# Delta rule of a decoder kernel: straight code, three terms moved off TensorE, and a new order on all engines

### What does this kernel compute?

```python
def step(carry, ins):
    s, mem = carry
    qt, kt, vt, dt, at, bt = ins
    ...
    alpha = jax.nn.sigmoid(at + asp * spike)
    beta = jax.nn.sigmoid(bt[..., None] + jnp.sum(spike * bsp, -1, keepdims=True))
    active = (jnp.sum(jnp.abs(spike), -1, keepdims=True) > 0).astype(qt.dtype)
    alpha = jnp.where(active > 0, alpha, jnp.ones_like(alpha))
    beta = beta * active
    s = s * alpha[..., None]
    pred = jnp.einsum('bhk,bhkv->bhv', kt, s)
    s = s + (beta * kt)[..., None] * (vt - pred)[:, :, None, :]
    out = jnp.einsum('bhk,bhkv->bhv', qt, s)
    return ((s, mem), out)
...
y = y * jax.lax.rsqrt(jnp.mean(y * y, axis=-1, keepdims=True) + EPS) * head_norm_w
```

### Which lines change?

The loop goes: in_turn calls `half` for all tiles in Python, so the program is straight, all waits are on constants, and `k.hold` and the register operations are left out. The three terms move. The spike term becomes a GpSimd product (push_logits) and a VectorE addition (raise_logits), after which ScalarE's Sigmoid reads SBUF. The query floor becomes a GpSimd addition (floor_y) into y squared, with one pass of head_norm behind it. The diagonal becomes a GpSimd product k times q (pair) and one wide pass with the 0/1 matrix head_sum. The preparation of alpha_spike in the stage ahead shrinks to one copy. `half` has a new order on all four engines.

```diff
     def in_turn(eng, front, half, end):
-        front((0, 0))
-        half(None, (0, 0), (0, 1))
-        with eng.Fori(0, LAST) as i:
-            for n in range(PER):
...
-                half((i, n), (i, n + 1), (i, n + 2))
-        half((LAST, 0), (LAST, 1), None)
-        end((LAST, 1))
+        front(0)
+        half(None, 0, 1)
+        for tile in range(NT - 2):
+            half(tile, tile + 1, tile + 2)
+        half(NT - 2, NT - 1, None)
+        end(NT - 1)
...
         def project_gates(y, hps):
-            pe.wait_ge(spikes_staged, upto(y))
             for hp in hps:
                 c, hc = slice(hp * TT, (hp + 1) * TT), slice(hp * P, (hp + 1) * P)
-                nc.tensor.matmul(F0[:, c], w.alpha[:, hc], uT[:, tokens(y)], start=True, stop=False)
-                for part in range(3):
-                    last = nc.tensor.matmul(F0[:, c], w.alpha_spike[:, part, hp, :], spikes_t[:, hp, :],
-                                            start=False, stop=(part == 2))
+                last = nc.tensor.matmul(F0[:, c], w.alpha[:, hc], uT[:, tokens(y)], start=True, stop=True)
...
         def diagonal(y):
-            for n in range(HB):
-                last = stay(lambda r: F1[r, wide(n)], lambda r: kS[u][r, n, :], lambda r: kSq[u][r, 1, wide(n)])
-            last.then_inc(diag_ready, 1)
+            pe.wait_ge(paired, upto(y))
+            pe.wait_ge(logq_ready, upto(y))
+            nc.tensor.matmul(F1[:, :], w.head_sum[:, :], pairs[:, :], start=True, stop=True).then_inc(diag_ready, 1)
...
         def head_norm(w_, y):
-            pe.wait_ge(q_eps_ready, upto(w_))
-            nc.tensor.matmul(E0[:, :], w.head_mean[:, :], q_eps[u][:, :], start=True, stop=False)
-            pe.wait_ge(ysq_ready, upto(w_))
-            nc.tensor.matmul(E0[:, :], w.head_mean[:, :], ysq[:, :], start=False, stop=True).then_inc(yms_ready, 1)
+            pe.wait_ge(floored, upto(w_))
+            nc.tensor.matmul(E0[:, :], w.head_mean[:, :], ysq[:, :], start=True, stop=True).then_inc(yms_ready, 1)
...
+        def push_logits(y):
+            pool.wait_ge(spikes_staged, upto(y))
...
+            pool.tensor_tensor(push[:, :, :], spikes_t[:, :, :], w.alpha_spike[:, :].unsqueeze(2).to_broadcast([P, DP, TT]),
+                               ALU.mult).then_inc(pushed, 1)
+        def pair(y):
+            pool.wait_ge(kSq_ready, upto(y))
...
+            pool.tensor_tensor(pairs[:, :], kSq[u][:, 0, :], kSq[u][:, 1, :], ALU.mult).then_inc(paired, 1)
+        def floor_y(w_):
+            pool.wait_ge(q_eps_ready, upto(w_))
+            pool.wait_ge(ysq_ready, upto(w_))
+            pool.tensor_tensor(ysq[:, :], ysq[:, :], q_eps[par(w_)][:, :], ALU.add).then_inc(floored, 1)
...
+        def raise_logits(y):
+            dve.wait_ge(logits, upto(y))
+            dve.wait_ge(pushed, upto(y))
+            dve.tensor_tensor(flat(alpha[par(y)]), F0[:, :], push[:, :, :].rearrange("p n t -> p (n t)"), ALU.add
+                              ).then_inc(raised, 1)
```

More of the change, by code:

```diff
@@ L1704, in delta_rule @@
     h_t, spikes_t = s.sb("h", [P, TT]), s.sb("spikes_t", [P, DP, TT], BF16)
+    push, pairs = s.sb("push", [P, DP, TT]), s.sb("pairs", [P, HB * T])
     kSq, kq, sq = two("kSq", [P, 2, HB * T]), two("kq", [P, 2, HB * T]), s.sb("sq", [P, 2, HB * T])
@@ L1871, in norms @@
         def norms(w_, y):
-            k.hold(pe)
-            if w_:
+            if w_ is not None:
                 pe.wait_ge(u_kept, upto(w_))
@@ L1941, in g_and_gt @@
             u = par(x)
-            k.hold(pe)
             pe.wait_ge(z_kept[l], upto(x))
             pe.wait_ge(gt0_made if l == 0 else gt_kept[l - 1], upto(x))
-            if l == 0 and w_:
+            if l == 0 and w_ is not None:
                 pe.wait_ge(gt_kept[TOP], upto(w_))
@@ L1967, in corrected @@
         def corrected(w_, y):
-            k.hold(pe)
-            if y:
+            if y is not None:
                 pe.wait_ge(counts_kept, upto(y))
@@ L2035, in half @@
             z_and_level(w_, x, 0)
-            if y:
-                project_gates(y, (0, 1))
-                project_gates(y, (2, 3))
+            if y is not None:
+                project_gates(y, range(DP))
+            if w_ is not None:
+                read_v(w_)
             g_and_gt(w_, x, 0)
-            if w_:
-                read_v(w_)
-            if y:
+            if y is not None:
                 beta_sums(y)
@@ L2179, in half @@
         def half(w_, x, y):
-            if y:
+            keep_z(x, 0)
+            if y is not None:
                 stage(y)
-            keep_z(x, 0)
-            if y:
-                gate(y)
-            if w_:
+            if w_ is not None:
                 keep_rv(w_)
             keep_z(x, 1)
-            if y:
-                exp_beta(y)
-                keep_kSq(y)
-                square(y)
-            if w_:
-                keep_u(w_)
-            keep_z(x, 2)
-            if w_:
-                square_y(w_)
-            if y:
-                log_norms(y)
+            if y is not None:
+                gate(y)
+                keep_kSq(y)
+            keep_z(x, 2)
+            if w_ is not None:
+                keep_u(w_)
+            if y is not None:
+                square(y)
+            if w_ is not None:
+                square_y(w_)
+            if y is not None:
+                log_norms(y)
+                log_queries(y)
+                exp_beta(y)
+            keep_z(x, 3)
+            if y is not None:
                 exp_norms(y)
-                log_queries(y)
-            keep_z(x, 3)
-            if w_:
+                query_eps(w_, y)
+            if w_ is not None:
                 log_y(w_)
                 inverse_y(w_)
-            if y:
-                query_eps(y)
             keep_z(x, 4)
@@ L2245, in front @@
         def front(y):
+            push_logits(y)
+            pair(y)
             scale(y, 0)
@@ L2250, in end @@
         def end(w_):
-            pass
+            floor_y(w_)
         def half(w_, x, y):
+            if y is not None:
+                push_logits(y)
             scale(x, 1)
@@ L2256, in half @@
             scale(x, 3)
-            if y:
+            if w_ is not None:
+                floor_y(w_)
+            if y is not None:
+                pair(y)
+            scale(x, 4)
+            if y is not None:
                 begin_gt(w_, y)
-            scale(x, 4)
-            if y:
                 scale(y, 0)
```

188 lines of the change are left out of this document (86 added, 102 removed).

### Where does the old version spend its time?

How to read it: one execution, slowest core, us unless ns; L and a number is a source line. 1 busy time by engine, 2 the same in 40 slices (tenths; PEclk the granted TensorE clock), 3 DMA queues, 4 the chain that set the end, 5 groups by cost and what they waited for, 6 DMA issues and landing times. The chain is left out here.

```text
span 2413.5 us, 93623 instructions
## 1 busy us (share of the span) xinstructions
PE 2153.6 (89%) x41293; PEld 1546.2 (64%) x41355; DVE 1458.3 (60%) x3155; ACT 1116.9 (46%) x1883; POOL 573.9 (24%) x640
## 2 busy tenths in 40 slices
PE   6999998789877697979999999999999997998998
PEld 3566666456525493258888878888888884456545
DVE  7878786466667636756666656666566674344204
ACT  1333334466676766644444434444444443233334
POOL 4655564022222102212222212222122222000100
PEclk8999999999989998969999989999999998976998
DMA  4000000000000001000000000000000001002001
GB/s 90 2 3 2 2 2 2 5 1 0 1 3 11 0 2 30 0 1 4 4 4 4 5 4 4 4 4 5 4 4 4 4 4 50 1 1 70 1 0 36
DMA packets 36506, 22.87 MB, mean 9 GB/s; under 512 B 16809, under 2 KB 32113, under 8 KB 36146
## 3 DMA queue, kind: packets, MB, share of 16 engines
q1 hardware_dynamic: 36146, 17.38, 2.9%
HBM read 15.28 MB, written 2.10 MB: 7 GB/s over the span
## 5 line engine op out<-in xcount | busy, mean ns | idle before, releaser
L1807 PE MATMUL psum<-dr_kq,dr_kSq 64*64 64x64 f32 x6144 | 227.9, 227 | 21.0 <-issue 15.3
L1807 PEld LDWEIGHTS psum<-dr_kq,dr_kSq 64*64 64x64 f32 x6144 | 207.2, 141 | 55.2 <-issue 51.5
L2224 POOL TENSOR_TENSOR dr_kSq<-dr_kSq,dr_decay 128x256 f32<-128x256 f32 x128 | 110.9, 866 | 442.2 <-PE psum L1807 442.2
L2136 ACT ACTIVATE dr_Y<-psum 128x256 f32<-128x256 f32 x160 | 63.2, 395 | 284.4 <-PE psum L1813 284.4
L1813 PE MATMUL psum<-dr_G,dr_CT 64*64 64x32 f32 x5120 | 190.8, 224 | 2.2 <-issue 2.2
L1807 PE MATMUL psum<-dr_GT,dr_Y 64*64 64x32 f32 x5120 | 184.7, 221 | 2.5 <-issue 2.5
L1813 PEld LDWEIGHTS psum<-dr_G,dr_CT 64*64 64x64 f32 x5120 | 172.4, 137 | 3.0 <-issue 2.6
L1807 PEld LDWEIGHTS psum<-dr_GT,dr_Y 64*64 64x64 f32 x5120 | 167.0, 136 | 6.5 <-issue 2.8
L1813 PEld LDWEIGHTS psum<-dr_Y,dr_GT 64*64 64x64 f32 x4096 | 134.1, 136 | 49.3 <-issue 43.2
L1813 PE MATMUL psum<-dr_Y,dr_GT 64*64 64x32 f32 x4096 | 149.0, 222 | 17.4 <-issue 17.4
L2379 DVE TENSOR_TENSOR dr_CT<-psum,dr_minus_masks 128x256 f32<-128x256 f32 x192 | 77.9, 419 | 101.7 <-PE psum L1807 101.5
(11 more groups left out here) (400 smaller groups left out, 5726.9 us busy)
## 6 DMA issues: line engine op xcount, KB each, us to landing
topk_w<-in_L_ffn_w_dram SPq DMA_DIRECT2D x16, 256.0 KB, 5.5
attn_w_x_rows<-in_x_dram SPq DMA_DIRECT2D x4, 512.0 KB, 6.1
out_dram<-store_rows SPq DMA_DIRECT2D x4, 512.0 KB, 3.6
dout_w<-in_L_attn_Wff_dram SPq DMA_DIRECT2D x3, 256.0 KB, 3.1
attn_w_rows<-in_L_attn_Wq_dram SPq DMA_DIRECT2D x1, 256.0 KB, 6.7
attn_w_rows<-in_L_attn_Wk_dram SPq DMA_DIRECT2D x1, 256.0 KB, 6.1
attn_w_rows<-in_L_attn_Wv_dram SPq DMA_DIRECT2D x1, 256.0 KB, 5.5
attn_w_rows<-in_L_attn_Wo_dram SPq DMA_DIRECT2D x1, 256.0 KB, 4.9
```

The source lines that it names most:

```text
L1807: last = nc.tensor.matmul(out(r), lhsT(r), rhs(r), start=True, stop=True)
L2136: act.activation(half_of(Y[l], l, 0), ZG[:, ZS].rearrange("p (m l) -> p m l", l=1 << l), ACT.Copy).then_inc(z_kept[l], 1)
L2224: pool.tensor_tensor(ks, ks, total.unsqueeze(2).to_broadcast([P, HB * (LR >> l), 1 << l]), ALU.mult).then_inc(kS_scaled[l], 1)
```

### How fast was the old version?

| | us |
|---|---|
| median of three runs | 2400.17 |
| lowest and highest run | 2399.0 and 2414.13 |
| profiled execution, its own time | 2415.23 |
| its span from first to last instruction | 2413.5 |
| TensorE busy (share) | 2153.6 (89%) |
| VectorE busy | 1458.3 (60%) |
| ScalarE busy | 1116.9 (46%) |
| GpSimd busy | 573.9 (24%) |
| mean granted clock of TensorE | 0.94 of full speed |

### What did the forecast say?

TensorE's own stream, stopped by its instruction supply, was taken as the bound; -55 for supply, -17 for seams and +3 for end tiles sum to -69 us, giving 2331 us on the 2400.2 median, range 2283 to 2368.

### Faster or slower?

Faster: a run takes 3.2% less time than it did.

The changed kernel took 2332.6 us (median of four runs, 2313.16 to 2342.17) against 2407.15 us for the kernel before on the same chip (2399.0 to 2418.45): ratio 0.9677, 95% interval 0.9596 to 0.9758. A repeat of the pair gave 0.9725 (0.9682 to 0.9767). The forecast was 2331 us, with a range of 2283 to 2368. The profiled execution (2313.16 us) is the fastest of the four.

What follows compares the result with a forecast made beforehand.

Steps and rivals of the forecast that it cites:

- What bounds it: Delta stage: TensorE's own stream sets the time, stopping when the next packet of 256 instructions is not there yet.
- The signs named for it: Delta stage: no stop above 2 us, 850 records, 6.7 packets, about 27.1 us a repeat, idle still "issue".
- Terms 1 to 4: TensorE's work per repeat: spike term 0.84, query floor 0.96, diagonal even, one wide group less 0.2; falls by 2.0 us.
- the wide group: TensorE's new order: seven wide groups instead of eight, two handovers saved, 0.2 us a repeat, bounds 0 and 0.4.
- Term 5: Delta stage's instruction supply: 6.72 packets a repeat, 27.1 us instead of 28.95, -55 us over thirty repeats.
- Term 6: Delta stage's loop seams: straight code has no jump, -17 us, bounds 0 and -17.
- Term 7: First and last tile: push and addition in front, floor_y at the end, less matmuls; +3 us, between +1 and +6.
- B: Delta stage: stops vanish and TensorE's own work is the bound, 25.3 us a repeat, 2276 us; chance 0.17.
- C: Delta stage: supply takes nearly all, stops as before, 28.4 us a repeat, smaller seam gain, 2373 us; chance 0.17.
- D: Delta stage: new wait of 0.5 us a repeat, push holding scale 1 or ScalarE holding G2, 2346 us; chance 0.09.
- E: Delta stage, slower: two stops per repeat long enough to bring the clock down, 31.4 us a repeat, 2460 us; chance 0.03.
- ScalarE's tight place: Between keep_z 1 and keep_z 2: about 4.6 us of ScalarE work against TensorE's 5.2, fits by some tenths.

Runs made afterwards that it cites:

- the merged kernel: Changed kernel with four narrow groups (read of v, correction, solve, outputs) each made one 512-column pass, true products left out: ratio 0.9471, -58 us.
- three shorter passes: Changed kernel with its three 128x512 passes (query norms, mean of y squared, diagonal) cut to 64 columns: ratio 0.9620, -22 us.
- the spike term's kernel: Changed kernel with the gates' spike term back on TensorE, twelve more 128x128 matmuls a repeat, GpSimd's multiplication gone: ratio 1.0149, +106 us.

### Why was the prediction right?

The time was 2332.6 where 2331 was forecast, but the terms did not all come out. That it was hit to 1.6 us is luck: executions of the changed kernel alone lie between 2313 and 2350 us, and the sum lacks a term of 17 us.

- **What bounds it.** Right: TensorE's own stream and the supply of its instructions. No other engine was waited for, and the merged kernel and the stops' place behind the packets show that the stops are the supply. The signs named for it came true: 850 records and 6.71 packets a repeat, no stop above 2 us in these repeats, idle time by "issue".
- **Terms 1 to 4 (2.0 us).** Own work fell by 27.41 - 25.92 = 1.5, which is 0.5 less than forecast, from 27.4 and not from the 27.1 that the best repeat gave. The gates' pass fell by the 0.84 forecast in the timeline (0.54 in the experiment), the query floor is 0.85 instead of 0.96, the diagonal is even (25.95 against 25.92), and the wide group gave nothing that can be seen.
- **Term 5 (-1.85 a repeat, "supply"): the number held, the mechanism failed.** It took 27.1 us from packets of 3.89 to 4.06 us. The repeat is 27.11 and 27.67, and packets came every 4.04 and 4.12, so the number is right; as a mechanism a price per packet is wrong. Sixty more instructions cost nothing that can be told, and one more pass added 0.85 us of own work and took no stop away. The repeat is own work plus stops, 1.2 to 1.4 us now. Before they were 1.06 without the seams, and 1.11 with the loop written out, so they grew by 0.1 to 0.3 us. From the loop written out to the change own work gave 1.5 us and the clock 0.3 to 0.6: in all 29.16 - 27.67 = 1.5 and 29.16 - 27.11 = 2.05, around the 1.85 of the term. That the stops grew so little although work fell fits that instructions fell with it (1,823 to 1,720 for 27.4 to 25.9 us, some 66 per microsecond both times). That the new order makes the stops fewer is not shown.
- **Term 6 (-17).** Right: 17 us, with an interval of 7 to 26.
- **Term 7 (+3)** was not told apart. Its wait is there: TensorE stands still for floor_y in two passes of head_norm behind the 28 repeats, 3.0 us together.
- **A term was missing.** The stages behind the delta stage are 17 to 18 us shorter. They took 387 us in the kernel before and with its loop written out, and 368 to 373 us in every other kernel here, also with the loop, the floor, the diagonal, the spike term or TensorE's order put back. Most of it, 59.30 - 47.00 = 12.3 us, is the clock in the MLP on the context (0.68 and 0.91). No single part that was put back brings it back; the new orders of ScalarE, VectorE and GpSimd were not tried alone. Why anything in the delta stage should matter a hundred microseconds later stays open.

By the profiles, TensorE's first to last matmul of the delta stage took 981.3 us before, 961.2 with the loop written out, and 897.5 and 916.8 in the two profiles of the change. From the loop written out that is -64 and -44 us, where terms 5 and 7 have -52: too large or too small can't be told. The stage as a whole gained 84 and 65 us where 69 were forecast, the stages behind it 18 and 17, and the whole executions differ by 102 and 76 us; the runs' ratios give 66 to 78.

**The rivals.** B (own work is the bound, 25.3 a repeat) is what the merged kernel comes near, at 25.84; with 1,720 instructions it doesn't happen. C would have had packets every 4.2 us. D's wait is not in the 28 repeats, though it was near: TensorE's old order finds one on ScalarE, and three shorter passes find one on VectorE. E's second half is real: the spike term's kernel stops for 1.6 us once a repeat, there for ScalarE and not for packets, loses the clock behind it and comes out at 1.0149. The change's stops, 1.2 us at most in the first profile, left the clock alone there; in the second, with stops up to 1.7 us, 0.30 us a repeat were lost.

**What was said to be hidden.** VectorE's busy time per repeat rose from 534.04/28 = 19.1 to 573.21/28 = 20.5 us. The added pass is 0.69 of it. The rest lies in its scale; VectorE's scale before and after, and GpSimd's three new passes after, for the earlier trace rows:

```profile
L2364 DVE TENSOR_TENSOR dr_kq<-dr_kq,dr_decay x128: 680/694/1073, 1068.2 to 2006.8; 128x512 f32<-128x512 f32 x128
L2364 DVE TENSOR_TENSOR dr_kq<-dr_kq,dr_alpha x32: 684/686/1527, 1064.5 to 1984.5; 128x512 f32<-128x512 f32 x32
```
```profile
L2370 DVE TENSOR_TENSOR dr_kq<-dr_kq,dr_decay x128: 679/922/1070, 1065.7 to 1920.0; 128x512 f32<-128x512 f32 x128
L2370 DVE TENSOR_TENSOR dr_kq<-dr_kq,dr_alpha x32: 969/1176/1527, 1061.7 to 1897.8; 128x512 f32<-128x512 f32 x32
...
L2202 POOL TENSOR_TENSOR dr_push<-dr_spikes_t,dr_alpha_spike x32: 1039/1190/1298, 1045.0 to 1876.6; 128x512 f32<-128x512 bf16 x32
...
L2217 POOL TENSOR_TENSOR dr_ysq<-dr_ysq,dr_q_eps x32: 1260/1262/1330, 1104.4 to 1935.0; 128x512 f32<-128x512 f32 x32
...
L2211 POOL TENSOR_TENSOR dr_pairs<-dr_kSq x32: 1267/1271/1277, 1052.7 to 1891.8; 128x512 f32<-128x512 f32 x32
```

The scale's median went from 694 to 922 ns where it reads decay and from 686 to 1176 where it reads alpha; its five instructions of a repeat, added up, take 1.09 us more. The new passes are not what they run into. In the 28 repeats floor_y and pair never run beside VectorE's scale, and push does beside one of the five. The scale by alpha now runs beside GpSimd's own scale by alpha, beside which nothing ran before; alone, a scale still takes 684 ns. So it is mostly the new places of the old instructions. The Trainium skill (SBUF — State Buffer, section SBUF: two separate sides) has the two engines exclude each other for a whole instruction. Of the 3.8 us a repeat that the prediction gave the three new passes by this, the trace shows 1008 - 684 ns = 0.3 us at most, in the scale beside push. It stayed hidden, as ScalarE's tight place did.

### What carries over to other kernels?

Split the repeat into TensorE's own work, stops that no engine ends, waits for engines and lost clock, and price an edit by the term that it touches. Work taken off TensorE counts as long as no other engine comes up behind it (here VectorE, after 1.6 us of it). Stops of supply are worth attacking by fewer, wider matmuls for the same columns: here they went away when a packet lasted TensorE 4.47 us on average. The kernel that showed it leaves out true products, so it gives the price and not a way to get it. When a part is moved back alone, look at who made its input in time before.
